# Attention and routed experts on one core: tile tables in the projection stage, routing weights before the first maximum, combining one half earlier, last sum in two column parts

### Which function is being tuned?

```python
xn = _layernorm(x, axis=-1)
x = x + attn(xn, W_kqv) + ffn(xn, ...)

# attn: the k, q, v projections, a linear position bias per head, softmax, values
score = jnp.einsum('bhsd,bhnd->bhsn', q, k) / scale + bias[None]
out = jnp.einsum('bhsn,bhnd->bhsd', jax.nn.softmax(score, axis=-1), v)

# ffn: the two best of eight experts with weights, and a shared MLP over all tokens
scores = softmax(logits, axis=-1)
topk_w, topk_i = jax.lax.top_k(scores, K)
topk_w = topk_w / (topk_w.sum(-1, keepdims=True) + 1e-20) * SCALE
y = sum over the chosen experts of topk_w * (silu(x @ w_gate) * (x @ w_up)) @ w_down
return y + silu(x @ sw_gate) * (x @ sw_up) @ sw_down
```

### What does the change do?

`tables`, which ran on VectorE (nine instructions) and GpSimd at the start of the expert stage, becomes a function of VectorE in the projection stage, called in the last tile behind the fourth chunk. The projection stage no longer waits for its stores; the waits stand at the start of the streams that use the data (`landed`). The buffers whose stores may still be under way and the tables move to longer-lived places. The numbers of the expert rows (`rows_of_y`) are computed by GpSimd at the start of attention, for both choices at a time. `weights()` is called before the first maxima. `combine` and `fetch` come one half earlier. The last sum's second half is done in two parts: the columns of the earlier head groups before the last output is scaled, and the last 64 columns after it.

```diff
@@ front, sync: end of the stage
-            for i in range(4):
-                sp.wait_ge(s[f"base_st{i}"], 16 * (NT // 4))
-                sp.wait_ge(s[f"qk_st{i}"], 16 * NT)
-            sp.wait_ge(s["xn_st"], 16 * NT)
...
-                sp.wait_ge(s[f"scat{i}"], 16 * NBLK)
+            keep["landed"].update(
+                xn=[(s["xn_st"], 16 * NT)],
+                lists=[(s[f"scat{i}"], 16 * NBLK) for i in range(2)],
+                rest=[(s[f"base_st{i}"], 16 * (NT // 4)) for i in range(4)]
+                     + [(s[f"qk_st{i}"], 16 * NT) for i in range(4)] + [(s["v_st"], 16 * NT), (s["ali_st"], 16)],
+            )
@@ front, vector
+            def tables():
+
+                c.link(v.tensor_tensor(count[:], region[:], region0[:], ALU.subtract))
+                c.link(v.tensor_scalar(nt_f[:], count[:], float(P - 1), None, ALU.add))
+                c.link(v.tensor_copy(nt_i[:], nt_f[:]))
+                c.link(v.tensor_scalar(nt_i[:], nt_i[:], 7, None, ALU.arith_shift_right))
+                c.link(v.tensor_copy(nt_f[:], nt_i[:]))
+                c.link(v.tensor_tensor_scan(end[:], one8[:], nt_f[:], 0.0, ALU.mult, ALU.add))
+                c.link(v.tensor_tensor(base[:], end[:], nt_f[:], ALU.subtract))
+                c.link(v.tensor_scalar(adj[:], em8[:], float(T // P), float(T // P * E), ALU.mult, ALU.add))
+                c.link(v.tensor_tensor(adj[:], adj[:], base[:], ALU.subtract))
+                c.link(v.tensor_scalar(back[:], adj[:], float(-P), None, ALU.mult))
+                c.link(v.tensor_scalar(t_exp, tile_no[:], end[0:1, 0:1], None, ALU.is_ge))
+                for e in range(1, E - 1):
+                    c.link(v.scalar_tensor_tensor(t_exp, tile_no[:], end[0:1, e:e + 1], t_exp, ALU.is_ge, ALU.add))
+                c.link(v.tensor_copy(t_blk, tile_no[:]))
+                for e in range(E):
+                    c.link(v.tensor_scalar(t_cmp, t_exp, float(e), adj[0:1, e:e + 1], ALU.is_equal, ALU.mult))
+                    c.link(v.tensor_tensor(t_blk, t_blk, t_cmp, ALU.add))
+                c.link(v.tensor_scalar(blk_i[:], t_blk, float(E * T // P - 1), None, ALU.min))
+                c.link(v.tensor_scalar(w_off_i[:, 0], t_exp, float(GU), None, ALU.mult))
+                c.link(v.tensor_scalar(w_off_i[:, 1], t_exp, float(DN), None, ALU.mult))
...
+                    if ch == 3 and n == NT - 1:
+                        tables()
             finish(NT - 1)
-            v.tensor_tensor(count[:], region[:], region0[:], ALU.subtract)
@@ experts, gpsimd (the 9 vector instructions and both functions of gpsimd go)
-            pool.wait_ge(s["tab"], TILE_LINKS)
-            links = Chain(pool, s["tab"], TILE_LINKS)
-            tables(links)
+            for sem_, value in keep["landed"]["xn"]:
+                pool.wait_ge(sem_, value)
...
             steps(pool, MOE_TILES, XB, step)
-            rows_of_y(links)
@@ experts, sync
-            sp.wait_ge(s["tiles_ready"], 1)
+            for sem_, value in keep["landed"]["lists"]:
+                sp.wait_ge(sem_, value)
@@ attend, sync
+            for sem_, value in keep["landed"]["rest"]:
+                sp.wait_ge(sem_, value)
@@ attend, gpsimd
+            rows = Chain(pool, s["pool_r"])
+            for e in range(E):
+                rows.link(g_.tensor_scalar(of_e[:], pick[:], float(e - E), keep["back"][:, e:e + 1],
+                                           ALU.is_equal, ALU.mult))
+                rows.link(g_.tensor_tensor(slot[:], slot[:], of_e[:], ALU.add))
...
-                else:
+                if x_no >= NK - 1:
                     pool.wait_ge(s["att_ok"], x_no + 1)
-                    combine(x_no - NK)
-                if x_no >= NK - 1:
-                    fetch(x_no - NK + 1)
-            combine(first - 1)
+                    combine(x_no - (NK - 1))
+                if NK - 2 <= x_no < first + NK - 2:
+                    fetch(x_no - (NK - 2))
@@ attend, vector
+            weights()
+
...
-            weights()
...
+                    late = D - GH * HD
+                    final(0, (0, D)).then_inc(s["fin_ok"], 1)
+                    final(1, (0, late))
                     output_last(g, 1, use2(g, UNITS))
                     dve.wait_ge(s["rec_ok"], 2 * GROUPS + 1)
-                    final(1)
+                    final(1, (late, D)).then_inc(s["fin_ok"], 1)
```

More of the change, by code:

```diff
@@ L113, in build @@
             em8=sb("em8", [P, E]),
+            back=sb("back", [P, E]),
         )
@@ L122, in build @@
                 raw_in=kernel_ctx.enter_context(nc.semaphore("raw_in")),
+                x_sb=[sb(f"x{i}", [P, TB, D]) for i in range(4)],
+                qk_out=[sb(f"qk_out{i}", [P, 2, TT], F32R) for i in range(4)],
+                v_out=sb("v_out", [P, TB, H, VW]),
+                tile_no=sb("tile_no", [1, MOE_TILES]),
+                tab=sb("tab", [P, 3 * MOE_TILES]),
+                w_off_i=sb("w_off_i", [1, 2, MOE_TILES], I32),
+                blk_i=sb("blk_i", [1, MOE_TILES], I32),
+                landed={},
             )
@@ L175, in front @@
         tri, ones = sb("tri", [P, P]), sb("ones", [P, P])
-        x_sb = [sb(f"x{i}", [P, TB, D]) for i in range(4)]
+        x_sb, qk_out, v_out = keep["x_sb"], keep["qk_out"], keep["v_out"]
+        tile_no, w_off_i, blk_i, back = (keep[k] for k in ("tile_no", "w_off_i", "blk_i", "back"))
+        t_exp, t_cmp, t_blk = (keep["tab"][0:1, i * MOE_TILES:(i + 1) * MOE_TILES] for i in range(3))
+        nt_i, nt_f = sb("nt_i", [P, E], I32), sb("nt_f", [P, E])
+        base, end, one8, adj = (sb(n, [P, E]) for n in ("base", "end", "one8", "adj"))
         xn = sb("xn", [P, TB, D])
@@ L179, in front @@
         xt_lo = [sb(f"xt_lo{i}", [P, KD, TT], F32R) for i in range(2)]
-        qk_out = [sb(f"qk_out{i}", [P, 2, TT], F32R) for i in range(4)]
-        v_out = sb("v_out", [P, TB, H, VW])
         gated = [sb(f"gated{i}", [P, TT]) for i in range(2)]
@@ L211, in front @@
         raw_in = keep["raw_in"]
+        INIT = 10
         KINDS = ["qk"] * 4 + ["v"] * 4 + ["g", "u"] * 3 + ["r"] + ["g", "u"] * 2 + ["m"]
@@ L304, in _ @@
             g.iota(token[:], [[P, NBLK]], base=0, channel_multiplier=1).then_inc(s["init"], 1)
-            pool.wait_ge(s["init"], 8)
+            g.memset(one8[:], 1.0).then_inc(s["init"], 1)
+            g.iota(tile_no[:], [[1, MOE_TILES]], base=0, channel_multiplier=0,
+                   allow_small_or_imprecise_dtypes=True).then_inc(s["init"], 1)
+            pool.wait_ge(s["init"], INIT)
             def power(n):
@@ L432, in place @@
                 v.tensor_copy(slot_c[n % 2][:], slot[:, :, n * TB:(n + 1) * TB]).then_inc(s["slot_ok"], 1)
+            def tables():
[19 more added lines that the diff above has]
+                c.link(v.tensor_scalar(w_off_i[:, 1], t_exp, float(DN), None, ALU.mult))
             moments(0)
-            dve.wait_ge(s["init"], 8)
+            dve.wait_ge(s["init"], INIT)
             c.link(v.memset(carry[:], 1.0))
@@ L524, in _ @@
             a.copy(s_dn[0][:], d32).then_inc(s["s_hi_ok"], 1)
-            act.wait_ge(s["init"], 8)
+            act.wait_ge(s["init"], INIT)
             for n in range(NT):
@@ L620, in _ @@
                     pe.wait_ge(s["s_lo_ok"], 2)
-                    pe.wait_ge(s["init"], 8)
+                    pe.wait_ge(s["init"], INIT)
                 for ch in range(SC):
@@ L637, in experts @@
         sb, ps, sem = stage(nc, ctx, keep)
-        ident, count, em8 = keep["ident"], keep["count"], keep["em8"]
+        ident = keep["ident"]
         wgu = [sb("wgu_hi", [P, KD * E * GU], F32R), keep["raw_gu"]]
@@ L647, in experts @@
         y_sb = [sb(f"y{i}", [P, D]) for i in range(XB)]
[L650 to L658, removed]
+        w_off_i, blk_i = keep["w_off_i"], keep["blk_i"]
         p_x = ps("pe_x", [P, KD, P])
@@ L662, in experts @@
         p_h, p_y = ps("pe_h", [P, 3, P]), ps("pe_y", [P, 512])
-        names = ("passed split_hi split tab tiles_ready pool_pro")
+        names = "passed split_hi split"
         s = {n: sem("e_" + n) for n in names.split()}
@@ L719, in io @@
                 eng.wait_ge(q[f"y_st{i}"], 16 * (n // XB + 1))
[L721 to L748, removed]
         @block.gpsimd
@@ L752, in _ @@
             g = nc.gpsimd
-            g.memset(one8[:], 1.0).then_inc(s["pool_pro"], 1)
-            g.iota(tile_no[:], [[1, MOE_TILES]], base=0, channel_multiplier=0,
-                   allow_small_or_imprecise_dtypes=True).then_inc(s["pool_pro"], 1)
-            pool.wait_ge(s["tab"], TILE_LINKS)
-            links = Chain(pool, s["tab"], TILE_LINKS)
-            tables(links)
+            for sem_, value in keep["landed"]["xn"]:
+                pool.wait_ge(sem_, value)
             def step(j, u, turn, first, last):
@@ L910, in _ @@
             v = nc.vector
[L911 to L923, removed]
             for e in range(E):
@@ L941, in _ @@
             pe.wait_ge(s["split"], 3 * E)
-            pe.wait_ge(s["tiles_ready"], 1)
```

(16 more changed lines are left out.)

### Where does the old version spend its time?

How to read it: one execution, slowest core, us unless ns; L and a number is a source line. 1 busy time by engine, 2 the same in 40 slices (tenths; PEclk the granted TensorE clock), 3 DMA queues, 4 the chain that set the end, 5 groups by cost and what they waited for, 6 DMA issues and landing times.

```text
span 2583.1 us, 55232 instructions
## 1 busy us (share of the span) xinstructions
PE 2420.8 (94%) x19312; PEld 1480.6 (57%) x19313; DVE 1913.7 (74%) x2882; ACT 1556.7 (60%) x3214; POOL 806.1 (31%) x953
## 2 busy tenths in 40 slices
PE   6999999982999999983899999999999999999998
PEld 5888888872999999971333333333333333333333
DVE  5666666644555555545999999999999999999993
ACT  3333333323333333320788888888888888888887
POOL 2222222226222222231011333333333333333334
PEclk9999999995999999995899999999999999999999
DMA  6989877640222222226234342535344342525321
GB/s 183 178 177 175 164 143 130 126 92 13 70 69 69 70 71 69 65 59 89 52 61 73 68 92 59 93 66 93 68 84 79 73 88 64 93 59 96 66 57 44
DMA packets 178202, 228.52 MB, mean 88 GB/s; under 512 B 43004, under 2 KB 127740, under 8 KB 177992
## 3 DMA queue, kind: packets, MB, share of 16 engines
q1 hardware_dynamic: 153336, 172.15, 34.3%
q0 software_dynamic: 22496, 50.69, 7.9%
q10 hardware_dynamic: 2176, 3.02, 0.3%
HBM read 131.60 MB, written 93.79 MB: 87 GB/s over the span
## 4 chain that ended last, share of the span: by engine, by line
issue 27%; POOL 17%; PE 7%; DVE 2%; DMA 0%; SPq 0%; POOLq 0%
POOL y_c L1134 4%; POOL y_c L1146 4%; POOL base_c L1147 3%; PE p_o L1365 3%; PE p L1355 2%; DVE part L1197 2%; POOL base_c L1143 2%; POOL out L1148 1%; POOL att L1124 1%; POOL base_c L1132 1%; PE p L1342 1%; DMA k_op<-ali_scratch 0%; POOLq L1102 0%; POOL q_op L1101 0%; SPq L1050 0%
## 5 line engine op out<-in xcount | busy, mean ns | idle before, releaser
L1197 DVE TENSOR_REDUCE part<-p 128x2 f32<-128x1024 f32 x1024 | 1241.0, 1221 | 103.2 <-PE p L1342 86.4
L1317 ACT ACTIVATE probs<-p 128x512 f32<-128x512 f32 x2048 | 1111.3, 597 | 174.6 <-PE p L1355 140.9
L1342 PE MATMUL p<-k_op,q_op 50*128 50x512 f32 x2048 | 760.6, 462 | 47.2 <-DMA k_op<-ali_scratch 36.2
L1355 PE MATMUL p<-q_op,k_op 51*128 51x512 f32 x2048 | 760.5, 452 | 8.9 <-DVE part L1197 8.3
L1365 PE MATMUL p_o<-probs,v_op 128*32 128x256 f32 x8192 | 655.5, 391 | 4.4 <-ACT o_sb L1305 0.8
L1355 PEld LDWEIGHTS p<-q_op,k_op 51*128 51x128 f32 x2048 | 311.7, 185 | 427.9 <-ACT probs L1317 347.8
L1365 PEld LDWEIGHTS p_o<-probs,v_op 128*32 128x32 f32 x8192 | 163.1, 108 | 359.1 <-ACT probs L1317 287.4
L1342 PEld LDWEIGHTS p<-k_op,q_op 50*128 50x128 f32 x2048 | 304.7, 188 | 62.6 <-issue 36.4
L1124 POOL TENSOR_TENSOR att<-o_t,rec 128x256 f32<-128x256 f32 x63 | 39.0, 619 | 793.6 <-DVE rec L1213 793.6
L763 POOL DMA_INDIRECT xe<-xn_scratch,ids x136 | 128.7, 946 | 391.8 <-DMA ids<-lists_scratch 390.5
L857 ACT CAST ht_hi<-pe_h 128x256 fp32r<-128x256 f32 x136 | 50.6, 372 | 287.2 <-PE pe_h L793 287.2
(11 more groups left out here) (177 smaller groups left out, 4163.8 us busy)
## 6 DMA issues: line engine op xcount, KB each, us to landing
qk_scratch<-qk_out SPq DMA_DIRECT2D x64, 512.0 KB
k_op<-qk_scratch SPq DMA_DIRECT2D x192, 128.0 KB
q_op<-qk_scratch SPq DMA_DIRECT2D x192, 128.0 KB
yr_scratch<-y SPq DMA_DIRECT2D x136, 128.0 KB
v_scratch<-v_out SPq DMA_DIRECT2D x16, 1024.0 KB, 12.2
v_op<-v_scratch SPq DMA_DIRECT2D x32, 512.0 KB, 9.7
x<-in_x SPq DMA_DIRECT2D x16, 512.0 KB, 4.5
xn_scratch<-xn SPq DMA_DIRECT2D x16, 512.0 KB
```

The source lines that it names most:

```text
L1197: v.tensor_reduce(part[c_ % 2][:, kh, :, qb], p1[use % 2][:], AX.X, ALU.max, negate=True).then_inc(s["s1_read"], 1)
L1317: a.activation(probs[kb % 4][:, h], p2[use % 3][:], ACT.Exp).then_inc(s["s2_read"], 1)
L1342: return t.matmul(p1[use % 2][:, x], q_op[u][lo:lo + S1_ROWS, pair, q0:q0 + P], k_op[u][lo:lo + S1_ROWS, pair, kh * 512:(kh + 1) * 512], s ...
L1355: t.matmul(p2[use % 3][:], k_op[u][lo:lo + S2_ROWS, pair, kb * P:(kb + 1) * P], q_op[u][lo:lo + S2_ROWS, pair, half * HQ:(half + 1) * HQ], ...
```

### What were the times without the change?

| | before |
|---|---|
| median of three runs | 2589.27 us |
| the profiled execution, its own time | 2584.93 us |
| its span | 2583.1 us |
| TensorE (PE) busy | 2420.8 us (94%) |
| VectorE (DVE) busy | 1913.7 us (74%) |
| ScalarE (ACT) busy | 1556.7 us (60%) |
| GpSimd (POOL) busy | 806.1 us (31%) |
| mean granted TensorE clock | 0.966 |
| GpSimd idle between its last expert instruction and its first of attention | 2.44 us |

### What happened to the run time?

The kernel now needs 1.6% less time.

The changed kernel takes 2543.62 us (median of four runs, 2543.03 to 2555.18) against 2588.28 us: a ratio of 0.9836, 95% interval 0.9808 to 0.9864, so 44.7 us less (35 to 50 us). The profiled execution is the slowest of the four: 2555.18 us, span 2553.4 us; the other three took 2543.0 to 2543.8 us.

What follows compares the result with a forecast made beforehand. TensorE works almost without a pause, so four places holding back the end were taken to count: 30, 1, 7.5 and 3 us, sum 41.5, taking 2589.3 to about 2548 us, range 2541 to 2557.

Steps and rivals of the forecast that it cites:

- The experts' start: Between projection and experts, where TensorE stood idle 59.69 us: TensorE starts on the experts earlier, 30 us in all.
- The first part: Before the experts: lists and gathers fit under VectorE's weight splitting, which then ends TensorE's wait; 27.3 us less.
- The second step: Expert stage starts about 3 us earlier: stores' wait falls from 8.9 to about 2.4 us, small VectorE instructions give back about 4.
- The 37 small VectorE instructions: Tables made in the projection's last tile: some 37 instructions of 0.2 us, giving back about 4 us.
- The risk of stretched gathers: Under VectorE's splits: if the four gathers are stretched, TensorE starts 3 to 5 us later, about 2552 us.
- The end of the expert stage: Change from experts to attention: GpSimd's row numbers leave the stage's end, about 1 us.
- The routing weights: Attention's first group: weights move into VectorE's wait before the first maximum; TensorE's 7.84 us wait goes, 7.5 us.
- The end: Kernel's end: GpSimd's last store moves up one half; VectorE's shortened last sum and its store end the kernel, about 3 us.
- The clock: TensorE, with shorter pauses, granted half clock for two further fortieths of the span: about 2605 us; slower given 0.01.

Runs made afterwards that it cites:

- the second trace of the changed kernel: The changed kernel run once more, unchanged, for another profile: median 2544.83 us, span of the trace 2542.5 us.

### Why was the prediction right, and where its terms were off?

The prediction was 2548 us with a range of 2541 to 2557; 2543.6 us was measured. The direction was right, and so was what drives each of the four terms: the tables, the row numbers, the routing weights and the last block of GpSimd each held the end back. Three of the four were mis-sized, and one step inside the first went the wrong way. By the traces the terms were 23.0, 4.3, 7.7 and 5.5 us instead of 30, 1, 7.5 and 3: 40.5 us against 41.5. That the misses of 7 us down and 6 us up cancel is luck.

The main cause of the gain: TensorE no longer waits for the tables that GpSimd computed between projection and experts. Before, the last of them was done at 622.64 and the first gather issued at 626.79; with the tables made by VectorE in the projection stage, the gather is issued at 586.57. The wait before the experts' first instruction fell from 59.69 to 27.39 us, and that instruction came 23.0 us earlier. With only this part of the change (tables in the projection stage, stores waited for where they are needed, row numbers moved to attention) the kernel took 2558.3 us against 2587.4, 29.1 us less. With only the three changes inside attention it took 2573.4 us, 14.1 us less.

- **The experts' start, forecast 30 us, was 23.0.** The forecast had two parts: the splits of the expert weights take the tables' place as what ends TensorE's wait (27.3 us), and the stage itself starts about 3 us earlier, as the wait for the stores goes. The first part was nearly right: from the start of the stage to TensorE's first instruction it took 49.6 us before and 24.9 after, 24.7 less, since a gather still ended the wait, 2.9 us behind the last split. The second step failed: the stage started 1.7 us later. The 37 small VectorE instructions, at 0.2 us each 7.4 us, were charged with about 4, without a reason for the rest. They took 11.2 us (560.51 to 571.72): most of them work on 136 elements and need 0.28 us and a further 0.03 between two. Behind them TensorE had stood 7.00 us and did its last 24 recorded matmuls of the projection at a granted clock of 0.50 (1.2 GHz), one every 0.21 us instead of every 0.12 us, which is some 2 us more. The last sum of the projection's last tile then came about 8 us later instead of 4 (its store was issued at 580.94 instead of 571.63, in an execution that was 1.2 us behind before the tables began). The store that is no longer waited for gave back 7.6 us (8.8 us from its issue to the next stage before, 1.2 after). This size varies: with the same projection stage as before, in the trace of the kernel with the three changes inside attention alone, it is 11.4 us from issue to stage (568.33 to 579.77).
- **The risk of stretched gathers came true and was left out of the sum.** The prediction named it as 3 to 5 us for TensorE if VectorE's splits hold up GpSimd's gathers. The first gather took 18.50 us under the splits, and TensorE started 2.9 us behind the last split. When VectorE paused until the first gather had landed, the gather took 1.01 us. The Trainium skill, SBUF — State Buffer, section Who interferes with whom, says that a VectorE instruction with two SBUF inputs contends with a GpSimd instruction that reads SBUF; by that rule the splits, which subtract one SBUF tile from another, hold up a gather that reads its indices from SBUF. The same section infers that `tensor_tensor` leaves the generation of a DMA's descriptors alone. This indirect gather was not left alone, by the 18.50 and 1.01 us, and the measurement decides; the runs don't tell whether the reading of its indices or the writing of its descriptors was held up.
- **The end of the expert stage, forecast 1 us, was 4.3.** VectorE's wait at the change to attention fell from 6.57 to 2.28 us. GpSimd's numbers of the expert rows, now computed at the start of attention, had run until 1159.93, and the expert stage couldn't end before. The forecast had no row of its own for this term, although the trace before has one: the 6.57 us that VectorE waited there.
- **The routing weights, forecast 7.5 us, were 7.7 by the trace and 4 to 5 by the medians.** They now stand in front of the first maximum, while VectorE waits for its operands. With the weights put back behind the first 32 maxima the kernel took 2548.7 us against 2543.6 and 2544.8. TensorE's one wait of 7.85 us was back, and attention was 8.8 us longer than in the second trace of the changed kernel.
- **The end, forecast 3 us, was 5.5 in every trace.** GpSimd now adds up its last block of output rows one half earlier, and VectorE's last sum ends the kernel. From the start of TensorE's last instructions to the end it is 10.8 to 10.9 us in the traces of the three kernels that add up late, and 5.2 to 5.3 us in the five traces with the earlier adding. With that alone put back the trace shows 10.9 us. The term that was mis-sized is what follows VectorE's last sum. A saving of 3 us in all, with a sum of a quarter of 1.23 us, would leave the end 6 us behind that sum (2580.1 against 2574.1); measured, it is 3.4 us behind it (2553.4 against 2550.01). The medians (2545.0 with it put back, 2544.8 without) don't resolve these 5.5 us.
- **The clock**, named as the strongest way to a slower kernel, did act, but for a fraction: behind the first 32 maxima of attention TensorE stayed at 1.2 GHz for 29 us in the execution first profiled (2555.18 us), and for about 11 us in the next trace of the same kernel (span 2542.5 us). A mean granted clock of 0.75 against 0.91 over 60 us shows it, and attention was 8.4 us longer. Why the two differ stays open. The prediction's price for two fortieths of the span at half clock, 2605 us, is not worked out there; two slices of 64.6 us lose at most 64.6 us, which gives about 2613.

In sum, the second trace of the changed kernel is shorter than the trace before by 23.6 us at the experts' start, 3.9 up to the start of attention and 13.1 in attention (weights, tail): 40.6 us. By the medians it is 42 to 45 us.

### What carries over to other kernels?

Between stages, ask for each engine what the next stage's first instruction needs, and move every small serial chain (tables, row numbers, weights) under a stretch where its engine waits anyway; and count a chain of dependent small instructions with its own rows: 0.3 us each here, 37 of them 11.2 us, plus the wait that they put into the engine behind them. When a wait goes, look who is next in line: under back-to-back VectorE subtractions of two SBUF tiles a gather of 1 us took 18.50 us. A gather that gates the stage is better issued ahead of them, if that costs VectorE nothing; that was not tried, and a pause in the subtractions for it gained nothing clear (2542.4 against 2543.6 and 2544.8 us), since it delayed them by as much. Effects of 5 us in 2,500 are read from stretches of the trace (a stage's length, the tail behind the last matmul) sooner than from four runs, which here spread over up to 12 us.

### What did the runs show of the hardware?

- One GpSimd instruction can last as long as VectorE's stream of two-input subtractions: 18.50, 18.24 (twice) and 18.23 us for an indirect gather that otherwise takes 0.94 to 1.09 us. It doesn't always last to the stream's end: in one trace the first gather came through after 4.92 us and the second was held for 12.94, and with a pause in the subtractions the fourth, issued when they ran again, took 1.59 us.
- TensorE's granted clock stayed at 0.50 (1.2 GHz) for 29 us at the start of attention's first group although it was busy for 28.91 of 29.23 us, and then rose to 1.00. The same kernel left half clock after about 11 us of the same work in another execution. At 0.50 one maximum with its scores and products took 2.16 us; at 1.00 it took about 1.24 us, where VectorE needs 1.23 us itself.
- The expert stage, from TensorE's first instruction to VectorE's first of attention, took 525.5 to 530.4 us in the six traces of kernels with the tables in the projection stage; this is part of the spread of whole runs, and no experiment here tells its cause.
